# SyncE's order of writes and reads in the three attention stages of a two-layer decoder

**Trace summary.** The page is one execution under the profiler, slowest core; times in us unless marked ns, Lnnn a source line. Parts: engine busy times, 40 slices in busy tenths (PEclk is TensorE's granted clock), DMA queues, the critical chain, the costliest instruction groups (busy, mean ns, idle before and its releaser), DMA issues. The chain is left out here.

```text
span 2072.2 us, 46774 instructions
## 1 busy us (share of the span) xinstructions
PE 1797.3 (87%) x16918; PEld 1371.9 (66%) x16918; DVE 1117.7 (54%) x3110; ACT 1075.3 (52%) x2831; POOL 646.0 (31%) x789
## 2 busy tenths in 40 slices
PE   5999999999389988999999996799994699998177
PEld 3677777776277775777777774578772476776177
DVE  4788888877467652222222223466554567665134
ACT  4999999999155553333333332355541344443022
POOL 2666666666422200000000002323313323211545
PEclk9999999999689999999999998799996799997589
DMA  6000000000355520000000002444321443423131
GB/s 205 2 2 2 0 0 0 0 1 1 80 141 132 135 58 1 1 1 1 0 0 0 0 1 93 119 116 101 93 55 45 110 116 88 121 65 113 70 104 54
DMA packets 50197, 115.31 MB, mean 56 GB/s; under 512 B 8232, under 2 KB 41042, under 8 KB 45918
## 3 DMA queue, kind: packets, MB, share of 16 engines
q1 hardware_dynamic: 47210, 106.65, 19.4%
q0 software_dynamic: 2816, 6.37, 0.9%
HBM read 82.38 MB, written 31.13 MB: 55 GB/s over the span
## 5 line engine op out<-in xcount | busy, mean ns | idle before, releaser
L1217 ACT ACTIVATE top_hT<-top_h_ps,L_ffn_b_sb 128x512 f32<-128x512 f32 x256 | 173.6, 687 | 223.6 <-PE top_h_ps L1155 223.1
L1164 PEld LDWEIGHTS top_y_ps<-down_sb,top_hT 128*128 128x128 f32 x2048 | 238.6, 192 | 30.1 <-issue 29.9
L847 ACT ACTIVATE cross_eT<-cross_st_ps 128x512 f32<-128x512 f32 x256 | 153.8, 602 | 192.8 <-PE cross_st_ps L759 191.3
L936 DVE TENSOR_REDUCE cross_nm<-cross_sn_ps 128x4 f32<-128x512 f32 x256 | 171.3, 685 | 131.4 <-PE cross_sn_ps L738 131.0
L1164 PE MATMUL top_y_ps<-down_sb,top_hT 128*128 128x128 f32 x2048 | 238.8, 275 | 0.0
L1155 PE MATMUL top_h_ps<-top_xT,up_sb 128*128 128x512 f32 x512 | 232.4, 597 | 0.0
L1326 DVE SCALAR_TENSOR_TENSOR top_acc<-top_y_ps,top_wt,top_acc 128x128 f32<-128x128 f32 x224 | 63.0, 344 | 310.5 <-PE top_y_ps L1164 310.5
L511 POOL TENSOR_TENSOR a_tw<-a_ex,a_rec 128x512 f32<-128x512 f32 x128 | 142.5, 1134 | 128.6 <-DVE a_rec L458 128.6
L422 DVE SCALAR_TENSOR_TENSOR a_qkv_i<-a_sg,a_qkv_ps 128x512 int32<-128x512 bf16 x192 | 125.0, 678 | 82.7 <-ACT a_sg L352 82.7
L1155 PEld LDWEIGHTS top_h_ps<-top_xT,up_sb 128*128 128x128 f32 x512 | 93.1, 192 | 93.5 <-issue 93.2
L376 ACT ACTIVATE a_ex<-a_dc 128x128 f32<-128x128 f32 x512 | 150.0, 297 | 1.3 <-DVE a_dc L446 1.1
(11 more groups left out here) (293 smaller groups left out, 4115.2 us busy)
## 6 DMA issues: line engine op xcount, KB each, us to landing
cross_qT<-scr_q SPq DMA_DIRECT2D x48, 384.0 KB
local_qT<-scr_q SPq DMA_DIRECT2D x24, 384.0 KB
cross_kT<-scr_k SPq DMA_DIRECT2D x32, 256.0 KB
scr_q<-cross_parts_q SPq DMA_DIRECT2D x16, 384.0 KB, 3.6
scr_k<-cross_parts_k SPq DMA_DIRECT2D x16, 384.0 KB, 7.5
cross_kT<-scr_k SPq DMA_DIRECT2D x16, 384.0 KB
scr_x<-top_blank SPq DMA_DIRECT2D x10, 520.0 KB, 7.4
top_xs<-scr_x SPq DMA_DIRECT2D x10, 520.0 KB, 3.7
```

The source lines that it names most:

```text
L847: nc.scalar.activation(eT[t % 2][:, 4 * c:4 * c + 4, :], st_ps[c % 2][:], ACT.Exp, scale=scale)\
L936: nc.vector.tensor_reduce(nm[:, 4 * c:4 * c + 4], sn_ps[c % 2][:], AX.X, ALU.max, negate=True)\
L1164: m = nc.tensor.matmul(y_ps[e % 2][:, b, :], hT[e % 2][:, c, b * S:(b + 1) * S], w["down"][:, e, c, :], start=(c == 0), stop=(c == FC - 1))
L1217: h = nc.scalar.activation(hT[e % 2][:, c, :], h_ps[c][:], ACT.Relu, bias=w["up_bias"][:, e, c:c + 1])
```

**Old kernel.**

| | before |
|---|---|
| median of 3 runs | 2075.98 us (2070.9 to 2083.68) |
| profiled execution, its own time | 2074.02 us |
| span of its trace | 2072.2 us |
| TensorE matmuls busy | 1797.3 us (87%) |
| TensorE weight loads busy | 1371.9 us (66%) |
| VectorE busy | 1117.7 us (54%) |
| ScalarE busy | 1075.3 us (52%) |
| GpSimd busy | 646.0 us (31%) |
| mean granted TensorE clock | 0.935 |
| moved by DMA | 115.31 MB, mean 56 GB/s |

**Task.**

```python
# layer 0, cross-attention ("cross0"): mask by length
scores = jnp.einsum('bhqe,bhke->bhqk', q, k) / math.sqrt(HD)
scores = jnp.where(mask[:, None, None, :], jnp.float32(-1000000.0), scores)
attn = jax.nn.softmax(scores, axis=-1)
out = jnp.einsum('bhqk,bhke->bhqe', attn, v)
# layer 1, chunked causal attention ("local"), chunks of 64
attn = jnp.einsum('bhcqd,bhckd->bhcqk', q, k) * SCALE
attn = jnp.where(mask, jnp.float32(-65000.0), attn)
attn = jax.nn.softmax(attn, axis=-1)
out_local = jnp.einsum('bhcqk,bhckd->bhcqd', attn, v)
# layer 1, cross-attention ("cross1"): rotary q and k, causal and padding masks
q = apply_rope(q)
k = apply_rope(k)
scores = jnp.einsum('bnhd,bmhd->bhnm', q, k) / jnp.sqrt(jnp.float32(HEAD_DIM))
```

**Change tried.** In each group SyncE's order becomes: q's write, the mask's read (with the wait for the scores of group g-2 ahead of it), k's write, q's reads, k's reads. The number and the size of the transfers are the same, and so are all semaphores.

```diff
                     sp.wait_ge(s["lo_q"], g + 1)
                     sp.dma_start(scr_q[g % 2].rearrange("i p t -> p i t"), parts["q"][:]).then_inc(s["written_q"], 16)
-                    rows_of("q", g, scr_q, qT)
-                    sp.wait_ge(s["lo_k"], g + 1)
-                    sp.dma_start(scr_k[g % 2].rearrange("i p t -> p i t"), parts["k"][:]).then_inc(s["written_k"], 16)
-                    rows_of("k", g, scr_k, kT)
                     if cross:
+                        need(sp, s["st_done"], 4 * GB * (g - 1))
                         sp.dma_start(kT[g % 2][KROWS:XROWS, :, :],
                                      scr_m[:, g * GT:(g + 1) * GT].unsqueeze(1).to_broadcast([PARTS, H, GT]))\
                             .then_inc(landed[g % 2], 16)
+                    sp.wait_ge(s["lo_k"], g + 1)
+                    sp.dma_start(scr_k[g % 2].rearrange("i p t -> p i t"), parts["k"][:]).then_inc(s["written_k"], 16)
+                    rows_of("q", g, scr_q, qT)
+                    rows_of("k", g, scr_k, kT)
```

**Effect.** Run time went down by 0.64%.

| | before | after |
|---|---|---|
| median, 17 runs each | 2077.78 us (2070.9 to 2086.5) | 2064.77 us (2058.76 to 2071.11) |
| ratio after / before | | 0.9936, 95% interval 0.9923 to 0.995 |
| profiled execution, its own time | 2074.02 us | 2065.05 us |
| span of its trace | 2072.2 us | 2063.2 us |
| TensorE matmuls busy | 1797.3 us | 1796.8 us |

The change makes the kernel 13.0 us faster by the medians (0.64% by the ratio). In the profiled pair the busy time of every engine is the same to within 1.3 us, and what went is idle time of TensorE: 274.9 us of the span before, 266.4 us after.

What follows compares the result with a forecast made beforehand. TensorE was taken to set the attention stages' time, waiting for rows only in first groups. Gains of 3 to 4 us (first stage), about 3 (third), about zero (local) and 2 (later groups) made 9 us: 2067 us, range 2057 to 2077.

Steps and rivals of the forecast that it cites:

- First groups of the cross stages: First groups of the first and third attention stages: first score 3 to 4 us sooner and about 3 us sooner.
- The working behind the first stage's number: First stage: 2.69 MB at 155 GB/s take 17.3 us, first score near 569 instead of 572.6.
- the gap in the queue: First stage, first group: about 2 us saved from a half-empty queue before k's reads.
- the mask at the tail: First stage, first group: about 2 to 3 us saved from the mask behind k's reads.
- The local stage: First group there: no mask, q's reads issued at 1293.03 must wait until 1295.19; gain about zero.
- The groups behind the first: TensorE busy for over 90% there; shorter transfers save some tenths at each group's edge, together 2 us.
- The feared side: All 24 groups: k's write no faster, rows 1 to 2 us late, near 2090 us; no chance of its own.

**Why the prediction was right, and where a step missed.**

**The cause.** Before, k's parts were written to HBM behind q's three reads on the same queue, and the write took 7.5 us from issue to landing; k's reads could not be issued until it had landed. With the write ahead of q's reads it lands in 2.4 to 3.2 us, while q's reads are still being issued, and k's reads follow at once. The DMA engines are then kept busy: from q's reads to the first score of the first stage they moved 205 GB/s instead of 154, and the stretch fell from 22.1 to 17.2 us. The gain is taken in two places, the first groups of the two cross-attention stages, where TensorE stands idle for the rows, and the last group of the first one. With k's write moved alone and the mask left at the end, the kernel took 2067.49 us against 2078.84 (ratio 0.9938), which cannot be told from the 0.9936 of the whole change; with the mask's read moved alone it took 2076.74 (0.9983). The Trainium skill, page "DMA: Bandwidth & Descriptors", section "Two DMAs through the same engine are not ordered", says that within one queue of one DMA engine descriptors start in order; the trace agrees, since the write lands 4 to 5 us sooner when 1,152 KB of reads no longer stand ahead of it.

**The time.** 2067 us was forecast, in 2057 to 2077, with 0.91 on a change within 1%. It came to 2064.77 us, 13.0 us off where 9 was said. The direction and the mechanism of the first groups held; one term of the sum was much too small. The 2067 us also stood 9 us below a median of three executions, 2075.98; over 17 executions the kernel before takes 2077.78, and that brought the forecast 1.8 us nearer than its sum was.

**First groups of the cross stages: held.** A first score 3 to 4 us sooner in the first stage and about 3 us sooner in the third was forecast. It came 3.3 and 3.8 us sooner behind q's write in the profiled pair, 3.1 and 3.2 in the means of three traces each. With the new order in the first groups alone the kernel fell 7.3 us. The working behind the first stage's number was right by luck: it gave 17.3 us for k's write and both sets of reads, as 2.69 MB at the old 155 GB/s, and the stretch from q's reads to the first score took 17.2 us, but with 3.5 MB at 205 GB/s. It had left out the next group's context and write of q, which share the engines, and that the rate would rise; the two errors cancelled.

**How those 3 us split: missed.** The sum had about 2 us for the gap in the queue and 2 to 3 us for the mask at the tail. With the mask moved alone the first score of the first stage came 0.3 us sooner (24.58 to 24.30 us), because the gap of the old order remained. On top of k's write it was worth 1.3 us in the first stage (22.79 to a mean of 21.49) and about 0.3 in the third, roughly, as single traces of one order differ by up to 1 us. The two parts do not add: each is worth what the other leaves to be seen.

**The local stage: nearly held.** Zero was forecast, since k's last part comes late there and no mask stands at the tail. From q's write to the first score the profiled pair shows 22.18 and 22.16 us; the means of three traces differ by 0.8 us. q's reads are issued 2.6 us later behind q's write, and from them to the first score it takes 2.6 us less.

**The groups behind the first: the step that failed.** The prediction took the rows to reach TensorE in time in all groups but the first, and gave the others "some tenths at each group's edge, together 2 us". In the first cross-attention stage (cross0) the rows were not in time: in the trace before, the first score of each group from the third to the last starts 0.09 to 0.16 us behind the last landing of its rows, where the new order leaves 2.2 to 3.0 us in the middle groups. In the local stage and the second cross-attention stage 5.0 to 7.6 us were to spare in the middle groups already. What the middle groups lost by it is small in the trace: cross0 gained 1.3 us there, its gaps of 0.42 and 0.72 us at 622.48 and 649.01 gone. The last group of cross0 was not looked at by itself. It starts late in the old order: TensorE no longer projects for groups to come, so a sequence takes 5.4 us instead of 6.5 in the mean, while the transfers still need about 21 us from the issue of q's reads (730.49) to the first score (751.49). TensorE stood idle for 2.62 us, and the granted clock fell to 0.50 for 6.8 us. In all four traces with k's write behind q's reads in that group the clock fell in or right behind an idle of 2.2 to 3.4 us, and the last eight sequences took 49.8 to 54.1 us. In the four with k's write ahead it stayed up three times and dipped once, and they took 45.6 to 48.2 us. That is 4.9 us, the largest single part of the gain; the idle ahead of the group is 2.4 us of it (means of 2.91 and 0.55 us), and the other 2.5 us, by subtraction and not measured apart, are left for the half clock. With the new order in the last groups alone the kernel fell 4.2 us. The other two stages have no such group: four sequences there take 28.2 us, and in the old order the rows of the last group landed 3.4 and 1.4 us before they were needed. The Trainium skill's page "TensorE: Matmul & The Clock Gate", section "Part 1: The HAM clock gate (the "warmup" mystery)", says that the array runs at half rate until it has been busy for a while, and its section "HAM oscillation — how this bites in real kernels" names a wait for DMA as what throws it back; the windows agree, 1.00 before the idle and 0.50 behind it.

**The feared side: did not come.** It was that the write would take as long in the company of the other transfers and q's rows would come 1 to 2 us late, group after group, to near 2090 us. q's reads are indeed issued 1.6 us later in the first group of cross0, but k's write takes 3.2 us, not 7.5, and k's reads, the last to come, are issued 5.9 us sooner. In the local stage and the second cross-attention stage rows 1 to 2 us late would have cost nothing in the middle groups, as at least 5.0 us were to spare there.

**Why the two profiled executions differ by only 9.0 us.** In the profile before, the clock came back about 8 us after the first score; in the one after, about 14. The two sequences behind it took 11.37 and 13.57 us. Over eight traces that stretch took 11.2 to 16.0 us, with no tie to the order of the transfers (16.0 with k's write alone ahead, 11.2 with the new order in the first groups alone). Beside these 2.2 us, 1.2 us are lost between the end of the first stage and the first write of q in the local stage (515.2 us before, 516.4 after, 516.1 to 518.3 in the other six traces), and 1.0 us behind the first scores of the two later stages. The profiled execution before was one of its faster ones, 2074.02 us against a median of 2077.78.

**What stays open.** With the new order in groups 1 to 6 alone the kernel fell 5.0 us (ratio 0.9976, 0.9963 to 0.999), while its trace shows 1.7 us gained in the middle of cross0 and 1.3 us lost in the middle of local. Which wait gives the rest was not found. Rows that land with nothing to spare may come late by other amounts in other executions, and 2 to 3 us to spare would cover that; no run shows it. Nor was it found why local gets longer: its middle takes 155.92 to 155.93 us in the five traces with the old order there, and 156.07, 156.28 and 157.23 us in the three with the new one.

**What to carry to other kernels.**

When a queue carries a store whose landing the next loads wait for, issue the store ahead of loads that nobody waits for yet, and weigh how much later these loads then start (here 1.6 us in the first stage, which paid, and 2.6 us in the local stage, which ate the gain); look at the median from issue to landing, and ask what stood ahead of it in the queue. Read the first and the last turn of each pipelined stage by themselves: engines lose their surrounding work there, the pace changes, and a late transfer that is covered in the middle is not covered at the end. Price a short idle of TensorE with the stretch of half clock behind it, from a stretch of the trace in which that happened.

**What was not expected of the hardware.**

Ahead of the last group of cross0 an idle of 2.2 to 3.4 us came with a granted clock of 0.50 in all four traces that have it, for about 3.4 us (new order in the middle groups alone) to 17 us (mask alone ahead); idles of 0.50 and 0.92 us left the clock at 1.00, and one of 0.78 us was followed by a dip of about 3.4 us, as was one of 1.50 us in a middle group with k's write alone moved. How long the half clock lasts differs from execution to execution: behind the first score of cross0 it took 7.4 to 20.5 us to come back, with the same program there.

The same transfers ran faster when they were issued without a gap. From q's reads to the first score of cross0 the DMA engines moved 152 to 166 GB/s in the four traces with k's write behind q's reads in the first group, and 187 to 205 GB/s in the four with it ahead.
